# One power for three norms, masked keys from PSUM by VectorE, natural token order, late weights and a new order in a four-stage transformer kernel

## The edit

- The three norms of x, x1 and x2 share one tile of statistics: one addition of eps, one power on 128x3 and one product for -mean/std. The norm of x3 keeps its own.
- The masked keys of stage c (c_KM) are made by VectorE straight from PSUM, bias and mask in one instruction; before, ScalarE copied the keys with the bias and GpSimd spread them. The keys' product goes to another PSUM bank (c1).
- Stage d keeps the natural order of tokens: ScalarE writes three shifted copies of the turned tile, where it wrote one. The matmul of back_scaled, which brought the row scales into natural order, is replaced by a 128x1 VectorE product (d_gcoef).
- The weights of the later stages are loaded behind the first tile's, and are prepared between the first steps.
- Every engine has a new order of parts.

```diff
+            def ln_pow(t, i):
+                need_batch(pool, "ln_var", t - LN_FROM + 1)
+                need_each(pool, lambda s: ln_done[s], t, -1)
+                sig(nc.gpsimd.tensor_tensor(ln_r[i][:, :], ln_v[:, :], halfneg[:, 0:1].broadcast_to([P, len(LN)]),
+                                            ALU.pow), "ln_rstd")
+            def ln_vareps(t, i):
+                need_each(dve, lambda s: s + "_stats", t, 1)
+                need_batch(dve, "ln_rstd", t - LN_FROM)
+                sig(v.tensor_scalar(ln_v[:, :], ln_mv[:, :, 1], LN_EPS, None, ALU.add), "ln_var")
+            def ln_negmean(t, i):
+                need_batch(dve, "ln_rstd", t - LN_FROM + 1)
+                sig(v.scalar_tensor_tensor(ln_n[i][:, :], ln_mv[:, :, 0], -1.0, ln_r[i][:, :], ALU.mult, ALU.mult),
+                    "ln_nmr")
...
-            def c_spread(t, i):
-                need(pool, "c_K", t + 1)
...
-                sig(nc.gpsimd.tensor_tensor(c_KM[:, :, :, :], k, m, ALU.mult), "c_KM")
-            def c_ks(t, i):
...
-                sig(nc.scalar.activation(c_K[:, :], c0[:, P:2 * P], ACT.Identity, bias=c_bk[:, :]), "c_K")
+            def c_spread(t, i):
+                need(dve, "c_k", t + 1)
+                need(dve, "c_S0", t)
+                need(dve, "c_S1", t)
+                k = c1[:, 0:P].unsqueeze(1).broadcast_to([P, J4, TOK])
+                m = jmask4[:, :].unsqueeze(2).broadcast_to([P, J4, TOK])
+                sig(v.scalar_tensor_tensor(c_KM[:, :, :], k, c_bk[:, :], m, ALU.add, ALU.mult), "c_KM")
...
             def d_xt(t, i):
-                copy(d_XP[:, 2:2 + TOK], d0[:, 0:P], "d_XP")
+                copy(d_XP[:, 1, :], d0[:, 0:P], "d_XP")
+                x, left, right = (a.rearrange("p (b s) -> p b s", b=2) for a in (d0[:, 0:P], d_XP[:, 0, :], d_XP[:, 2, :]))
+                copy(left[:, :, 1:SEQ], x[:, :, 0:SEQ - 1], "d_XL")
+                copy(right[:, :, 0:SEQ - 1], x[:, :, 1:SEQ], "d_XR")
...
             def d_down(t, i):
-                need(pe, "d_grs", t + 1)
-                sig(mm(d1[:, P:P + 1], back_scaled[:, :], d_s[:, 12:13], True, True), "d_acc")
+                sig(last, "d_acc")
+            def d_gcoef(t, i):
+                sig(v.tensor_scalar(d_s[:, 13:14], d_s[:, 12:13], wstat[:, 6:7], None, ALU.mult), "d_gq")
...
             run(act, [
-                (2, b_qs), (5, d_xt), (4, c_exps0), (2, b_exp), (4, c_exps1), (2, b_pt), (4, c_pt0), (1, a_pt),
-                (3, z_t), (3, c_masks), (4, c_pt1), (0, a_norm), (5, d_tanh), (2, b_os), (1, b_norm), (4, c_ot),
-                (0, a_xt), (1, b_xt), (3, c_norm), (0, a_qkvs), (1, b_gxs), (3, c_xt), (1, b_tanh), (1, b_sigmoid),
-                (5, d_gt), (3, c_ks), (3, c_vs), (4, d_norm), (3, c_qs), (1, b_ks), (0, a_exp), (4, d_scale)])
+                (5, d_scale), (2, b_ks), (1, a_exp), (5, d_xt), (4, c_exps0), (2, b_exp), (4, c_exps1), (2, b_pt),
+                (1, a_pt), (4, c_pt0), (3, z_t), (3, c_masks), (4, c_pt1), (5, d_tanh), (2, b_os), (4, c_ot),
+                (0, a_xt), (1, b_norm), (-1, a_norm), (3, c_norm), (1, b_xt), (3, c_xt), (0, a_qkvs), (1, b_gxs),
+                (3, c_qs), (5, d_gt), (1, b_tanh), (3, c_vs), (1, b_qs), (1, b_sigmoid), (4, d_norm)])
...
             run(pe, [
-                (1, b_queries), (5, d_down), (3, c_scores), (4, d_turn), (1, b_scores), (0, a_turnp),
-                (4, d_hidden), (3, c_turnp0), (1, b_turnp), (2, z_turn), (3, c_turnp1), (0, a_mix), (2, z_down),
-                (3, c_values), (1, b_values), (-1, a_turn), (3, c_turno), (0, b_turn), (3, c_down), (-1, a_proj),
-                (0, b_gatevals), (2, c_turn), (-1, a_scores), (4, d_turng), (2, c_proj), (0, b_keys)])
+                (3, c_turnp0), (1, b_turnp), (2, z_turn), (0, a_mix), (3, c_turnp1), (2, z_down), (3, c_values),
+                (1, b_values), (3, c_turno), (-1, a_turn), (3, c_down), (0, b_turn), (-1, a_proj), (2, c_turn),
+                (0, b_gatevals), (2, c_proj), (-1, a_scores), (4, d_turng), (0, b_queries), (0, b_keys),
+                (4, d_down), (2, c_scores), (3, d_turn), (0, b_scores), (-1, a_turnp), (3, d_hidden)], {-1: late_sums, 0: late_taps, 1: late_rest, 2: late_end})
...
             run(dve, [
-                (1, a_recip), (2, b_maxes), (4, c_max1), (-1, bn_x), (0, nmr_x), (-1, aggr_x), (3, z_sum),
-                (2, b_vsum), (3, z_end), (-1, vareps_x), (3, bn_x2), (1, a_end), (3, aggr_x2), (1, bn_x1),
-                (3, vareps_x2), (1, aggr_x1), (4, c_recips), (1, vareps_x1), (4, c_normalise), (1, nmr_x1),
-                (2, b_recips), (5, d_silu), (3, nmr_x2), (5, d_gabsmax), (4, c_end), (5, d_grsc), (5, d_grcp),
-                (5, d_gscale), (4, bn_x3), (4, aggr_x3), (1, b_compare), (4, vareps_x3), (1, b_ranks), (4, nmr_x3),
-                (4, d_absmax), (1, b_masks), (4, d_rsc), (0, a_max), (4, d_rcp), (4, d_unscale), (5, d_end),
-                (3, c_max0)])
+                (2, b_maxes), (-1, bn_x), (3, z_sum), (2, b_vsum), (3, z_end), (1, a_end), (3, bn_x2), (1, bn_x1),
+                (4, c_recips), (-1, aggr_x), (3, aggr_x2), (1, aggr_x1), (4, c_normalise), (1, ln_vareps),
+                (5, d_silu), (2, b_recips), (1, ln_negmean), (5, d_gabsmax), (4, c_end), (4, bn_x3), (5, d_grsc),
+                (4, aggr_x3), (4, vareps_x3), (5, d_grcp), (5, d_gcoef), (5, d_gscale), (1, b_compare),
+                (3, c_spread), (1, b_ranks), (4, nmr_x3), (1, b_masks), (4, d_absmax), (4, d_rsc), (4, d_rcp),
+                (0, a_max), (5, d_end), (4, d_unscale), (3, c_max0), (3, c_max1), (0, a_recip)], {-1: late_sums, 0: late_quant, 1: late_copies, 2: late_rest})
```

More of the change, by code:

```diff
@@ L44 @@
 LOOP_FROM, LOOP_TO = (LAG_MAX + 3) // 2 * 2, (TILES + LAG_MIN) // 2 * 2
[L46 to L51, removed]
+SETUP_FIRST = 4
+SETUP_SUMS, SETUP_BIAS = SETUP_FIRST + 4, SETUP_FIRST + 13
+SETUP_Q = SETUP_BIAS + 8
+SETUP_V = SETUP_Q + TAPS * HC + TAPS + 2
+LN = (("x", 2), ("x1", 0), ("x2", -2))
+LN_FROM, LN_TO = -2, TILES + 2
+EVENTS = """x_stats x1_stats x2_stats x3_stats x3_rstd
+ x3_nmr a_xn a_T a_XT a_qkv a_q a_k a_v a_S a_max a_P a_recip a_PT a_PTs a_O a_x1 a_xb
+ ln_var ln_rstd ln_nmr x_bn x1_bn x2_bn x3_bn x3_var
  b_xn b_T b_XT b_gx b_q b_k b_GX b_Q b_K b_th b_sg b_cmp b_rank b_mask b_wv b_VP b_V
@@ L54 @@
  z_ZP z_1 z_2 b_V1 b_V2 z_Z z_T z_ZT z_out z_x2
- c_xn c_T c_XT c_qkv c_Q c_K c_V0 c_V1 c_KM c_ng c_S0 c_S1 c_max0 c_E0 c_max1 c_E1
+ c_xn c_T c_XT c_k c_qkv c_Q c_V0 c_V1 c_KM c_ng c_S0 c_S1 c_max0 c_E0 c_max1 c_E1
  c_PT0 c_PT1 c_P0 c_P1 c_O c_r c_n c_OT c_OTs c_out c_x3 c_xb
- d_xn d_am d_sc d_rs d_q2 d_q3 d_T d_XP d_y d_th d_g d_gam d_gsc d_grs d_g2
+ d_xn d_am d_sc d_rs d_q2 d_q3 d_T d_XP d_XL d_XR d_y d_th d_g d_gam d_gsc d_grs d_gq d_g2
  d_GT d_GTs d_acc d_out""".split()
@@ L121, in moe_transformer @@
         stat = {s: [sb(f"st_{s}{i}", [P, 16]) for i in range(2)] for s in ("x", "x1", "x2", "x3")}
+        ln_mv, ln_v = sb("ln_mv", [P, 3, 2]), sb("ln_v", [P, 3])
+        ln_r, ln_n = ([sb(f"{s}{i}", [P, 3]) for i in range(2)] for s in ("ln_r", "ln_n"))
+        ln_done = {"x": "a_xn", "x1": "b_xn", "x2": "c_xn", "x3": "d_xn"}
         a_xn, a_XT = sb("a_xn", [P, P]), sb("a_XT", [P, 2, P])
@@ L154, in moe_transformer @@
         d_s = sb("d_s", [P, 16])
-        back_scaled = sb("back_scaled", [P, P])
-        d_XP = sb("d_XP", [P, (SEQ + 2) * 2])
+        d_XP = sb("d_XP", [P, TAPS, TOK])
         d_th, d_g2 = sb("d_th", [P, HID]), sb("d_g2", [P, HID])
@@ L177, in need, with need_batch, need_each @@
                 eng.wait_ge(ev[name], min(count, TILES))
+        def need_batch(eng, name, batches):
+            if not isinstance(batches, int) or batches > 0:
+                eng.wait_ge(ev[name], batches)
+        def need_each(eng, event, t, more):
+            for s, off in LN:
+                if not isinstance(t, int) or 0 <= t + off < TILES:
+                    need(eng, event(s), t + off + more)
         def gate(eng, name):
@@ L203, in run @@
                 step(program, n, n % 2)
+                if n in after:
+                    after[n]()
             with eng.Fori(LOOP_FROM // 2, LOOP_TO // 2) as i:
@@ L208, in run @@
                 step(program, n, n % 2)
[L211 to L218, removed]
+        first_weights = [
+            (ident[:, :], consts["ident"]), (batch_f[:, :, :], consts["batch"]),
+            (m_wv[:, :].rearrange("d (e k) -> d e k", e=E), w["m_wv"].rearrange("e d k -> d e k")),
+            (c_bq[:, :], w["c_bq"])]
         weights = [
@@ L236, in _, with late @@
         def _(sp):
-            for dst, src in setup_weights:
-                sp.dma_start(dst, src).then_inc(w_setup, 16)
+            for dst, src in first_weights:
+                sp.dma_start(dst, src).then_inc(w_first, 16)
+            def late():
+                for dst, src in late_weights:
+                    sp.dma_start(dst, src).then_inc(w_late, 16)
             def load(t, i):
@@ L258, in _ @@
             run(sp, [
```

(149 more changed lines are left out.)

77 lines of the change are left out of this document (30 added, 47 removed).

## What the kernel has to compute

```python
def reference(x, ctx_1024, mask, ...):
    x = x + xattn0(layernorm(x), ctx, ctx, ...)         # a: one head of 128, softmax(q k^T) v
    x = x + switch_head(layernorm(x), ...)              # b, z: 8 heads of 64, 5 experts, 2 chosen
    x = x + xattn1(layernorm(x), ctx, ctx, mask, ...)   # c: 16 heads of 8, masked softmax, Wo
    x = x + bit_ffn(layernorm(x), ...)                  # d: quantised, 512 hidden
    return x

def layernorm(x, eps=1e-5):
    m, v = mean(x, -1), var(x, -1)
    return (x - m) / sqrt(v + eps)

def switch_head(x, Wq, Wk, Ws, Wd, Wv, Wo):
    wv = top2_mask(x @ Ws) * sigmoid(x @ Ws)
    v = einsum('bthe,btek->bhtk', wv, einsum('btd,edk->btek', x, Wv))
    attn = softmax(q * dh ** -0.5 @ k^T) @ v
    return einsum('bthe,bthk,ekd->btd', top2_mask(x @ Wd), attn, Wo)

def bit_ffn(x, w1, conv_w, conv_b, w2):
    # act_quant: rows to 127 levels by their absmax; weight_quant: to -1, 0, 1 by the mean of |w|
    h = act_quant(x) @ weight_quant(w1).T
    h = silu(depthwise_conv3(h, conv_w) + conv_b)        # 3 taps along the 64 tokens of a batch
    return act_quant(h) @ weight_quant(w2).T
```

## Where the time went without the edit

| what | before |
| --- | --- |
| time, median of 3 runs | 1441.97 us |
| time of the profiled execution | 1441.4 us |
| its span in the trace | 1439.6 us |
| TensorE (PE) busy | 1238.6 us, 86% |
| TensorE weight loads (PEld) | 905.6 us, 63% |
| ScalarE (ACT) busy | 1063.6 us, 74% |
| VectorE (DVE) busy | 1050.6 us, 73% |
| GpSimd (POOL) busy | 867.7 us, 60% |
| granted TensorE clock, mean | 0.972 of full speed |

### One profiled run, no edit

The page is one execution under the profiler, slowest core; times in us unless marked ns, Lnnn a source line. Parts: engine busy times, 40 slices in busy tenths (PEclk is TensorE's granted clock), DMA queues, the critical chain, the costliest instruction groups (busy, mean ns, idle before and its releaser), DMA issues.

```text
span 1439.6 us, 41643 instructions
## 1 busy us (share of the span) xinstructions
PE 1238.6 (86%) x13012; PEld 905.6 (63%) x13012; DVE 1050.6 (73%) x3433; ACT 1063.6 (74%) x3713; POOL 867.7 (60%) x721
## 2 busy tenths in 40 slices
PE   2688988998998899899889988988898998889876
PEld 1466666666666666666666666666666666666653
DVE  4457777777777876777777787787778777877762
ACT  0467877877787786787778778777877887787753
POOL 1465666676566656667656665766676576667530
PEclk9888999999999998999999999999999999999986
DMA  3000000000000000000000000000000000000000
GB/s 76 12 13 9 17 9 15 15 12 10 15 15 7 15 15 7 15 15 13 8 15 15 8 14 15 15 7 15 15 9 13 15 15 7 15 15 12 5 7 6
DMA packets 42706, 19.65 MB, mean 14 GB/s; under 512 B 6885, under 2 KB 42279, under 8 KB 42666
## 3 DMA queue, kind: packets, MB, share of 16 engines
q1 hardware_dynamic: 39578, 17.70, 4.3%
q10 hardware_dynamic: 3088, 1.46, 0.4%
HBM read 14.95 MB, written 4.19 MB: 13 GB/s over the span
## 4 chain that ended last, share of the span: by engine, by line
POOL 50%; issue 32%; PE 8%; DVE 4%; ACT 4%; POOLq 1%; DMA 1%; SPq 0%; ACTq 0%; DVEq 0%
POOL b_VP L307 17%; POOL z_P L326 17%; POOL st_x L284 8%; PE bank L560 6%; POOL c_KM L340 2%; POOL a_xb L292 2%; POOL c_xb L331 2%; PE bank L563 1%; POOL b_cf L314 1%; ACT d_xn L519 1%; POOL b_wv L298 1%; ACT c_E L476 1%; POOLq L175 1%; DVE z L908 1%; ACT c_V L356 1%
## 5 line engine op out<-in xcount | busy, mean ns | idle before, releaser
L284 POOL TENSOR_TENSOR st_x<-st_x,halfneg 128x1 f32<-128x1 f32 x256 | 138.4, 548 | 459.4 <-DVE st_x L843 459.3
L326 POOL TENSOR_TENSOR z_P<-b_O,b_cf 128x2560 f32<-128x2560 f32 x64 | 290.7, 4542 | 5.2 <-POOL b_cf L314 0.2
L307 POOL TENSOR_TENSOR b_VP<-b_wv,b_GX 128x2560 f32<-128x2560 f32 x64 | 286.6, 4479 | 5.0
L476 ACT ACTIVATE c_E<-bank,c_max 128x64 f32<-128x64 f32 x1024 | 230.3, 393 | 12.1 <-DVE c_max L900 8.8
L560 PE MATMUL bank<-W1K,d_XP 128*128 128x512 f32 x384 | 188.3, 628 | 0.0
L356 ACT ACTIVATE b_O<-bank 128x260 f32<-128x260 f32 x128 | 42.6, 384 | 113.5 <-PE bank L560 113.5
L560 PEld LDWEIGHTS bank<-W1K,d_XP 128*128 128x128 f32 x384 | 69.9, 195 | 79.4 <-issue 79.4
L457 ACT ACTIVATE b_E<-bank,b_max 128x64 f32<-128x64 f32 x512 | 114.7, 391 | 4.1 <-DVE b_max L895 4.1
L563 PE MATMUL bank<-ident,z_Z 128*128 128x128 f32 x192 | 35.5, 294 | 80.8 <-DVE z_Z L912 74.7
L908 DVE TENSOR_TENSOR z<-z_P 128x1280 f32<-128x1280 f32 x64 | 97.5, 1523 | 0.0
L852 DVE TENSOR_SCALAR st_x<-st_x 128x1 f32<-128x1 f32 x256 | 52.7, 206 | 61.2 <-POOL st_x L284 61.2
(11 more groups left out here) (172 smaller groups left out, 3494.9 us busy)
## 6 DMA issues: line engine op xcount, KB each, us to landing
cin<-ctx_dram SPq DMA_DIRECT2D x128, 64.0 KB, 1.9
xin<-x_dram SPq DMA_DIRECT2D x64, 64.0 KB, 1.7
out_dram<-y SPq DMA_DIRECT2D x64, 64.0 KB, 1.6
mrow<-mask_dram SPq DMA_DIRECT2D x64, 0.1 KB
w1raw<-w_dram SPq DMA_DIRECT2D x1, 256.0 KB
w2raw<-w_dram SPq DMA_DIRECT2D x1, 256.0 KB
m_wq<-m_wq_dram ACTq DMA_DIRECT2D x1, 256.0 KB, 4.6
m_wk<-m_wk_dram ACTq DMA_DIRECT2D x1, 256.0 KB, 4.7
```

Of the source, the lines that this page charges most:

```text
L284: sig(nc.gpsimd.tensor_tensor(stat[s][i][:, 9:10], stat[s][i][:, 8:9], halfneg[:, :], ALU.pow), s + "_rstd")
L307: sig(nc.gpsimd.tensor_tensor(b_VP[:, :, :, :], g, v, ALU.mult), "b_VP")
L326: sig(nc.gpsimd.tensor_tensor(z_P[:, :, :, :], a, c, ALU.mult), "z_ZP")
L476: last = nc.scalar.activation(c_E[:, h, g % J4, g // J4, :], bk[:, g * SEQ:(g + 1) * SEQ], ACT.Exp, bias=c_max[:, h, g:g + 1])
```

## On the chip

The edit saved 2.9% of the run time.

The changed kernel takes 1399.06 us (median; 1398.58 to 1403.01), the kernel before took 1441.58 us beside it. The ratio is 0.971, with a 95% interval of 0.969 to 0.9735: 2.9% faster, some 42 us. The profiled execution of the changed kernel took 1403.01 us with a span of 1400.9 us.

The account below looks back on a forecast made before the run. TensorE was taken to pace the steady loop; 1.0 us a tile, 64 us over 64 tiles, and 8 us of setup off 1442 gave 1370 us. The forecast was 1372 us, between 1318 and 1432.

Parts of the forecast that it names:

- The z_Z wait should shrink most: Steady loop: TensorE's 1.28 us a tile wait for z_Z, summed by VectorE, shrinks through VectorE's new order; 0.8 us a tile.
- c_max1 ahead of b_max: VectorE's list in the loop: c_max1, 0.68 us ahead of the z sums, moves; part of the 0.8 us a tile.
- The column product that leaves TensorE: Loop, TensorE: the product with back_scaled goes, 0.33 us, of which 0.2 us a tile was counted.
- At b_xn I expect nothing.: TensorE's 0.80 us wait for the second norm: no gain, one power replaces three but waits for all three statistics.
- The rest of the loop: Loop: keys' spread off GpSimd and earlier x3 norm gain about what ScalarE's two copies and VectorE's 128x512 spread cost.
- Of 15.9 us of setup I count 8.: Setup: first statistics start once first weights are in; late weights still block VectorE before the second step; 8 us gained.
- The way to slower: Loop: three-column power costs 1.1 us more, ScalarE's copies eat the z_Z gain; 0.5 us a tile lost, 1466 us; slower 0.11.

## Review

### Why the prediction was right in direction and high in the gain

The forecast was 1372 us with a range of 1318 to 1432 us; 1399 us lies inside, and the gain was 42 us where about 70 were counted.

**The main cause.** The kernel gained because d_end, VectorE's instruction that writes the output tile y, was put ahead of d_unscale, which makes the tile d_q and has to wait for ScalarE. With that one swap made in the kernel before, and nothing else, it took 1401.66 us, 0.9718 of before (0.968 to 0.9755), against 0.9712 (0.969 to 0.9735) with the whole change. The road, as the traces show it: y is written before VectorE stands waiting for ScalarE; SyncE issues the store, and the next load of x, which stands behind that store in its list, follows. With the swap alone the statistics of x find their tile there, where VectorE stood 0.65 us a tile for it before. The z sums, which stand behind the statistics in VectorE's list, are done earlier against TensorE's transposes of their result z_Z, and TensorE's wait of 1.28 us a tile for z_Z vanished. In one step of the loop before, z_Z came 0.64 us after ScalarE's copy of another tile, b_PT, for which the same transposes wait; with the swap it came 0.29 us ahead of it. The Trainium skill, page "Perfetto Trace Analysis", section "Tensor Engine Instruction (MATMUL, LD_WEIGHTS)", says that "ACT/DVE/GPSIMD are strict FIFO". The trace agrees: in the kernel before, z sums of 1.5 us, whose input GpSimd had finished at 676.4 us, began at 684.30 us, behind 0.3 us of statistics that had waited for a load.

**"The z_Z wait should shrink most"; 0.8 us a tile were counted.** The wait and the road were the right ones, and the size was somewhat too large: with the swap alone a step of the loop went from 20.92 to 20.25 us, 0.67 us less. The whole wait of 1.28 us did not become time, because the transposes must also wait until ScalarE has copied b_PT out of their bank; before the change that wait was hidden behind the one for z_Z, and with the swap alone it stands there with 0.88 us. Freed from it by another bank, the changed kernel went on to 1391.9 us only, for z_Z came up again with 0.44 us. Why 0.67 us were won, more than the 0.4 us between the two waits, is not shown.

**c_max1 ahead of b_max, named as a part of that term.** VectorE's second set of maxima, 0.68 us, was to leave the road to the z sums. This did nothing: moved alone it gave 1439.49 us, 0.9978 of before. VectorE came to the statistics 0.6 us earlier and waited 0.6 us longer for the load, 1.35 us for 0.74 us in one step. Two causes had been named for one wait, and only the one that came last counted.

**The column product that leaves TensorE, 0.33 us, of which 0.2 were counted.** Nothing came of it: put back into the changed kernel, it gave 1398.99 us, and a step of the loop took 20.38 us with it and 20.39 us without. TensorE waits for d_q shortly after it, and that wait is 0.56 us without the column and 0.39 us with it; a busy TensorE is not paced by its own work at every point.

**"At b_xn I expect nothing."** In sum that held. TensorE's wait for b_xn, the second norm, fell from 0.78 to some 0.04 us, but waits for VectorE's tile d_q (0.56 us) and ScalarE's copy c_OT (0.27 us) came up instead.

**The rest of the loop, counted as nothing.** The shared power, the keys on VectorE, the natural order and the new lists were taken to give back about what they cost. Together they cost: with the whole change a step takes 20.39 us, 0.14 us more than with the swap alone, some 9 us over 64 tiles, if the swap is worth the same in both. Two traces of either side agree (20.39 and 20.38 us for the changed kernel without and with the column, 20.25 us for the old one with the swap, with and without c_max1 moved too). In the whole time this is hidden, 1399.06 against 1401.66 us with overlapping intervals, in part because the changed kernel starts earlier. A part of it is ScalarE's two extra copies: without them, and so without the convolution, a step takes 20.29 us. The steady loop alone was 0.53 us a tile shorter, where 1.0 was counted: of the 0.47 missing, 0.13 belong to z_Z, 0.2 to the column and 0.14 to the rest.

**"Of 15.9 us of setup I count 8."** It was 2.8 us at the first output in the two profiled runs, and some 2 to 7 us by the first outputs of eight kernels, four with either start. The lead was 18.8 us at the first bias addition, fell to 7.3 us when VectorE had prepared the late weights in one piece of 10.6 us, and to 2.8 us by the end of the filling of the pipeline. That the late weights would stand in the way was foreseen, and its price was too low. This is read from the traces; no run had the setup alone changed.

**The way to slower: a power on three columns for three times the price.** It did not come. The 128x3 power took 0.86 us where a 128x1 took 0.55 us. The other half of that way, ScalarE's two extra copies, was real but small: without them the changed kernel took 1394.5 us, 4.5 us less.

### What to carry to other kernels

Look for loads that stand behind a store in the same issuing list: the store's wait for its data delays them, and what waits for the load can be a short instruction at the head of much longer work. Where an engine runs in list order, put the part that sends something outside ahead of a part that is about to wait. A vanished wait need not pay its whole length, here 0.67 of 1.28 us, so look up what else the same instruction needs, and when that comes, before counting; work taken off a busy engine can pay nothing where a wait follows soon after it. Measure the loop by itself too: two kernels with the same time can differ there, where one of them starts earlier.

### What the runs showed of the hardware that had not been expected

The power on GpSimd, by the view of its lines after (busy us, mean ns, idle before), took 0.86 us on 128x3 and 0.55 us on 128x1. If it grows evenly, an estimate from these two widths, each further column costs 0.16 us, ((0.863 - 0.553)/2), beside a base of some 0.4 us:

```profile
L317 POOL TENSOR_TENSOR ln_r<-ln_v,halfneg 128x3 f32<-128x3 f32 x68 | 58.7, 863 | 62.1 <-DVE ln_v L925 54.9 <-DMA m_wq<-m_wq_dram 7.0
L309 POOL TENSOR_TENSOR st_x<-st_x,halfneg 128x1 f32<-128x1 f32 x64 | 35.4, 553 | 20.7 <-DVE st_x L898 20.7
```

SyncE takes 0.7 us from the issue of a store to the issue of the load behind it in one step and 1.1 us in the next, in turn. Before the change, two steps in a row, in the timeline of SyncE's issues:

```profile
659.78 0.36 SPq L256 DMA_DIRECT2D out_dram<-y  x1
660.47 0.34 SPq L245 DMA_DIRECT2D xin<-x_dram  x1
...
680.32 0.35 SPq L256 DMA_DIRECT2D out_dram<-y  x1
681.43 0.33 SPq L245 DMA_DIRECT2D xin<-x_dram  x1
```

The loop's body holds two steps, so that one of the two loads follows the loop's turn; that this is the cause of the 0.4 us was not tried. VectorE's wait for the load went with it, 0.32 us in the first of these steps and 0.74 us in the second.
